# Two-layer decoder, second layer: a down product and half a query projection take another place in TensorE's queue; last norm, root and store by halves of 128 rows

## Chip, core and metric

One core of one Trainium2 chip runs the whole program in one launch. The metric is the device time of one execution in microseconds (us). The granted clock of TensorE is told in parts of its full speed: 1.00 is 2.4 GHz, 0.50 is 1.2 GHz.

## What is computed

Two decoder layers over x of 8 batch elements, 256 rows, 256 columns, all in f32. Each layer is three blocks with a residual and a layer norm behind each. The first layer (multi-query attention, cross attention, a block of attention and a mixture of eight experts by token) is not touched. The second layer is:

```python
x = layernorm(x + ssm(x))              # y[t] = tanh(a)*y[t-1] + b*x[t]; y @ w_out.T + b_out
x = layernorm(x + xattn(ctx, ctx, x))  # 16 heads of 16, queries from x, keys and values from ctx
x = layernorm(x + ffn(x))
# ffn, one expert for each batch element:
scores = x.mean(axis=1) @ Wr + br
e = argmax(scores)
h = relu(x @ W1[e] + b1[e])            # 256 -> 1024
out = h @ W2[e] + b2[e]                # 1024 -> 256
```

## The kernel before

Every engine has an instruction list of its own, written out by hand; semaphores join them. An engine works its list in order, so a wait holds back all that stands behind it.

The second layer is a loop over bodies b from -2 to 10 (`BODIES`), a software pipeline over the eight batch elements: body b holds the state-space block of element b+1, the attention of element b, the expert's choice and up product of element b-2 and the down product of element b-3. `has(c)` leaves out what lies outside 0 to 7. Bodies 3 to 6 therefore have all parts, bodies 0 to 2 no down product of an element behind them, body 7 and later no new x. On TensorE a body is four windows (`window`, line 1461), one for each quad of heads Q = 4b to 4b+3. A window holds: `score` of quad Q; `weighted` of quad Q-2 (probabilities by values); `before()`; some identity transposes in the first bodies (`awake_in`, line 1170); `scoreT` of quad Q-1 (scores again, transposed, with the row maxima subtracted); `turn_max` of quad Q (line 1145, the transposes of the row maxima); `after()`. `scoreT` writes the score banks that VectorE's maximum passes (`max_quad`, line 1961) read, so each of its halves waits for four of the eight passes of quad Q.

The first window of body b calls `a0` as `before()` and `b0` as `after()`. In the kernel before, `a0` holds, in this order: the transposes of x of element b+1 (`X3T`, line 1096, behind a wait for x from VectorE, line 1613); the router product of element b-2 (`ROUTE`, two products with 8 columns); the second half (f = 4 to 7) of the down product of element b-3 for its first 128 rows (`ffn_down(b-3, 0, 1)`; the first half was issued at the end of body b-1). `b0` holds the second half of the query projection of element b (`Q1H`) and half of the down product for the other 128 rows.

These products go to two banks of PSUM, `F_BANK`, by the parity of a tag: X3T, ROUTE and Q1H have even tags and take turns on one bank, DOWN0 and DOWN1 have odd tags and take the other. The list `fills1` (line 485) gives the order of fills; a fill waits (`FC.free`) until the fill before it on that bank is copied out. ScalarE copies X3T (line 1033) and Q1H (`masked_half`, line 1010, two activations); VectorE adds DOWN (line 1970) and reads ROUTE (line 1975). On ScalarE's list a body begins with the copy of X3T, then the exponentials of quad 4b-1 (line 1002), then the copies of Q1H.

At the end (body 10, element 7) VectorE adds the two down products as they come (line 1970), then does the statistics of both halves of 128 rows (line 1622), POOL the root (line 736, a power of -0.5 on 128 x 2), VectorE the scaling of both halves (line 1613), and SP one store of 256 KB (line 667).

Of the kernel before, what the change touches and what calls it, by code (L numbers as in the profile page):

```python
# [8 lines left out]
ALU = mybir.AluOpType  # L9
# [3 lines left out]
P = 128  # L13
B = 8
S = 256
D = 256
T2 = S // P
# [13 lines left out]
EPS = 1e-5  # L31
# [11 lines left out]
def build(nc, A, out):  # L43
    with ExitStack() as ctx:
# [37 lines left out]
        wv1, wk1, wq1, wo1 = (cw[:, 2 * i:2 * i + 2, :] for i in range(4))  # L82
# [9 lines left out]
        evens = sb("evens", [P, 1])  # L92
        odds = sb("odds", [P, 1])
# [5 lines left out]
        half = sb("half", [P, T2])  # L99
# [277 lines left out]
        def apart(eng):  # L377

            eng.nop(nofuse=True)
# [32 lines left out]
        def has(c):  # L412
            return 0 <= c < B
# [67 lines left out]
        def DOWN(c, t):  # L481
            return (DOWN0, DOWN1E if c == B - 1 else DOWN1)[t]
        BODIES = range(-2, B + 3)

        def fills1():

            order = [(0, K0H), (0, K1H), (0, V1)]
            for b in BODIES:
                for c, i in ((b + 1, X3T), (b - 2, ROUTE), (b, Q1H), (b - 3, DOWN(b - 3, 1)),
                             (b + 1, SSM), (b - 2, UP0),  # L490
                             (b - 2, UP(b - 2, 1)), (b - 1, PROJ1), (b - 2, UP2),
                             (b + 1, X4T), (b - 2, UP3), (b + 1, Q0H), (b - 1, X5T), (b - 2, DOWN0)):
                    if has(c):
                        order.append((c, i))
            return order
# [20 lines left out]
        def _(sp):  # L516
# [146 lines left out]
                sp.dma_start(c2, A["b2"][bass.ds(e, 1)].rearrange("b n -> (b n)").partition_broadcast(P)).then_inc(exW2_in, 16)  # L663

            def store_c(c):
                sp.wait_ge(f_out, c + 1)
                sp.dma_start(out[c:c + 1].rearrange("e (a p) n -> p (e a) n", p=P), xF[c % 2][:]).then_inc(out_done, 16)

# [20 lines left out]
            for b in BODIES:  # L689
# [10 lines left out]
                    x_load(b + 3)  # L700
                if b + 2 > 0 and has(b + 2):
                    mask_load(b + 2)
            sp.wait_ge(out_done, 16 * B)


        @block.gpsimd
        def _(g):
# [21 lines left out]
            g.wait_ge(const_in, 16 * 12)  # L729
            g.tensor_copy(lens[:], lens_i[:]).then_inc(len_ok, 1)  # L730
            g.wait_ge(len_ok, 1)

            def root(n, k):

                g.wait_ge(n.var, k)
                g.tensor_tensor(n.rstd[:], n.ve[:], half[:], ALU.pow).then_inc(n.root, 1)  # L736
# [75 lines left out]
            for b in BODIES:  # L812
                if has(b + 1):
                    g.wait_ge(x3_ok, b + 2)
                    residual(x3, bout[:], xb, x3b_ok)
                    root(nC, 2 * (b + 1) + 2)
                if has(b - 3):
                    root(nF, b - 2)
                if has(b - 2):
                    g.wait_ge(exW2_in, 32 * (b - 1))  # L820
                    residual(x5, experts[b % 2][3], rF[b % 2], f_r)
                if has(b - 1):
                    root(nA, b)
                if has(b + 1):
                    g.wait_ge(x4_ok, b + 2)
                    residual(x4, bo1[:], x4b[(b + 1) % 2], x4b_ok)
                if has(b + 2):
                    root(nC, 2 * (b + 2) + 1)
                if has(b + 3):
                    gather(b + 3)  # L830
# [3 lines left out]
        def _(a):  # L834
# [192 lines left out]
            masked_half(0, K0H, 0, kk, (bke, bko), (even, odd))  # L1027
            for b in BODIES:

                if has(b + 1):  # L1030
                    FC.full(a, b + 1, X3T)
                    for t in range(D2):
                        ins = a.activation(x3T[:, t, :], FC.ps(X3T)[:, t, :], ACT.Copy, scale=bvec[:, t:t + 1])  # L1033
                    FC.copy(ins, X3T)
                if quad(4 * b - 1):
                    exp_quad(4 * b - 1)
                if has(b):
                    masked_half(b, Q1H, 1, qq, (bqe, bqo), (evens, odds))

                if has(b):  # L1040
                    exp_quad(4 * b)
                if has(b - 2):
                    ffn_up(b - 2, 0)

                if has(b - 2):
                    ffn_up(b - 2, 1)
                if has(b):
                    exp_quad(4 * b + 1)
                if has(b - 2):
                    ffn_up(b - 2, 2)  # L1050

                if has(b + 1):
                    copy_w(FC, b + 1, X4T, x4T[:])
                if has(b - 2):
                    ffn_up(b - 2, 3)
                if has(b + 1):
                    masked_half(b + 1, Q0H, 0, qq, (bqe, bqo), (evens, odds))
                if has(b):
                    exp_quad(4 * b + 2)
                if has(b - 1):  # L1060

                    FC.full(a, b - 1, X5T)
                    for t in range(D2):
                        ins = a.activation(x5T[:, t, :], FC.ps(X5T)[:, t, :], ACT.Copy, accum_out=msum[:, t:t + 1])
                    FC.copy(ins, X5T)
# [3 lines left out]
        def _(pe):  # L1069
# [429 lines left out]

            def body(b):  # L1500
                def a0():
                    if has(b + 1):
                        pe.wait_ge(x3_ok, b + 2)
                        turn(FC, b + 1, X3T, x3)
                    if has(b - 2):

                        FC.out(pe, b - 2, X5T)
                        FC.free(pe, b - 2, ROUTE)
                        for d in range(D2):
                            ins = mm(FC.ps(ROUTE)[0:1, 0, 0:E], msum[:, d:d + 1], wr[:, d, :], d, D2)  # L1510
                        FC.fill(ins, ROUTE)
                    if has(b - 3):
                        ffn_down(b - 3, 0, 1)

                def b0():
                    if has(b):
                        halfT(b, Q1H, 1, wq1, x4T)
                    if has(b - 3):
                        ffn_down(b - 3, 1, 0)
# [65 lines left out]
        def _(v):  # L1585
# [380 lines left out]
            def down_out(c, t):  # L1966
                i = DOWN(c, t)
                v.wait_ge(f_r, c + 1)
                FC.full(v, c, i)
                FC.copy(v.tensor_tensor(rF[c % 2][:, t, :], FC.ps(i)[:, 0, :], rF[c % 2][:, t, :], ALU.add), i)  # L1970
# [13 lines left out]
            def add_ps(c, i, other, dst):  # L1984
                FC.full(v, c, i)
                FC.copy(v.tensor_tensor(dst, FC.ps(i)[:], other, ALU.add), i)  # L1986
                FC.out(v, c, i)

            def heads_after(Q):
                if quad(Q):  # L1990
                    add_max(HC, Q)
                if quad(Q - 2):
                    head_out(HC, Q - 2)
# [9 lines left out]
            for b in BODIES:  # L2003
# [7 lines left out]
                    pick(b - 2)  # L2011
                if has(b - 3):
                    down_out(b - 3, 0)
                heads_after(4 * b)
                if has(b + 1):

# [11 lines left out]
                if has(b + 1):  # L2028
                    v.wait_ge(x3b_ok, b + 2)
                    add_ps(b + 1, SSM, xb[:], r[:])  # L2030
                    stats(nC, 2 * (b + 1) + 1, 2 * (b + 1) + 1, r)
                if has(b - 3):
                    FC.out(v, b - 3, DOWN(b - 3, 1))
                    stats(nF, b - 3, b - 3, rF[(b - 3) % 2])

# [7 lines left out]
                if has(b + 1):  # L2043
                    need(v, x4b_ok, b + 1)
                    finish_norm(nC, 2 * (b + 1) + 1, r, x4, x4_ok)
                if has(b - 3):
                    need(v, out_done, 16 * (b - 4))
                    finish_norm(nF, b - 3, rF[(b - 3) % 2], xF[(b - 3) % 2], f_out)

# [85 lines left out]
```

## Time and profile before

| what | us |
| --- | --- |
| median of 3 runs | 1238.27 |
| lowest and highest run | 1234.82, 1238.38 |
| the profiled execution, its own time | 1235.51 |
| its span, from first to last instruction | 1233.7 |
| second layer's bodies 0 to 10 in it, from 864.8 | 368.9 |
| mean granted clock of the span | 0.97 |

Every row below is of the profiled execution; its span is 1.8 us shorter than its time. Times count from the start of the span. In an order of time a row gives start, duration, engine, line, what it writes from what it reads, and in brackets how long the engine was idle just before and which instruction ended that. A row with "x8" stands for eight instructions on end; one product of f32 blocks is two instructions.

### The profile page before, as it was taken

What the parts mean: (1) busy time and instruction counts of PE and PEld (TensorE: products, weight loads), DVE (VectorE), ACT (ScalarE), POOL (GpSimd) and SP (SyncE); (2) the same over time, 40 slices, a digit from 0 to 9 for tenths busy, and PEclk for the clock granted to TensorE, in tenths of its full rate; (3) what the DMA queues carried; (4) which work ended last, traced back from release to release, by engine and by line L of the source; (5) the groups of instructions that cost most, each with busy time, mean ns of one, the idle gap of its engine ahead of it and who ended that gap; (6) DMA issues with size and microseconds to landing.
All of it is one profiled execution on the core that took longest, in us unless ns stands there. A gap on an engine that the chain in (4) does not pass through costs nothing. (4 is left out here: it accounts for less than half of the span.)

```text
span 1233.7 us, 20736 instructions
## 1 busy us (share of the span) xinstructions
PE 1144.5 (93%) x7260; PEld 832.7 (67%) x7260; DVE 631.2 (51%) x2164; ACT 489.1 (40%) x1233; POOL 194.2 (16%) x261
## 2 busy tenths in 40 slices
PE   7999999999999999988999999996887999999986
PEld 6777877777777777665656655564555676667765
DVE  3255757565656656555411211124667777777641
ACT  4354535354545445323222222220344444454531
POOL 0101121211212112220100000004222222221000
PEclk9999999999999999999899999999788999999999
DMA  6101002020202020054311111112111333133222
GB/s 218 66 12 60 27 27 77 27 78 27 77 18 78 27 92 22 11 181 144 124 46 46 43 43 48 48 39 64 45 45 57 93 107 118 48 100 101 79 90 90
DMA packets 56055, 84.58 MB, mean 69 GB/s; under 512 B 9619, under 2 KB 38675, under 8 KB 54803
## 3 DMA queue, kind: packets, MB, share of 16 engines
q1 hardware_dynamic: 52882, 74.87, 18.6%
q0 software_dynamic: 3072, 8.39, 2.1%
q8 instruction: 61, 1.00, 0.3%
q14 instruction: 40, 0.32, 0.1%
HBM read 62.69 MB, written 20.55 MB: 67 GB/s over the span
## 5 line engine op out<-in xcount | busy, mean ns | idle before, releaser
L1071 PE MATMUL bank<-s_w,s_tT 128*128 x312 | 140.5, 593 | 0.6 <-ACT s_tT L975 0.6
L1002 ACT ACTIVATE s_w<-bank,s_mcol 128x256 f32<-128x256 f32 x256 | 97.0, 489 | 77.9 <-PE bank L1071 77.6
L1961 DVE CUSTOM_DVE_ANT_0 s_w<-bank,s_ki 128x256 f32<-128x256 f32 x256 | 90.6, 419 | 13.8 <-PE bank L1071 13.7
L1071 PEld LDWEIGHTS bank<-s_w,s_tT 128*128 128x128 f32 x312 | 56.2, 190 | 56.7 <-issue 56.7
L1071 PE MATMUL bank<-s_xT,s_wq 128*128 128x256 f32 x336 | 86.6, 401 | 3.4 <-ACT s_xT L860 2.3
L842 ACT ACTIVATE s_probs<-bank,s_nmax 128x256 f32<-128x256 f32 x128 | 59.5, 471 | 74.2 <-DVE s_nmax L1786 74.2
L1786 DVE TENSOR_REDUCE s_nmax<-bank 128x2 f32<-128x512 f32 x64 | 44.0, 687 | 61.1 <-PE bank L1071 61.0
L1071 PEld LDWEIGHTS bank<-s_xT,s_wq 128*128 128x128 f32 x336 | 64.3, 202 | 15.4 <-issue 4.0
L1071 PE MATMUL bank<-s_probsT,s_V 128*128 128x256 f32 x256 | 69.1, 393 | 2.9 <-ACT s_probsT L908 1.4
L1071 PE MATMUL bank<-s_KT,s_QT 128*128 128x256 f32 x256 | 66.6, 384 | 1.1 <-ACT s_probs L842 1.1
L1834 DVE TENSOR_REDUCE s_nmp_e<-bank 128x2 f32<-128x512 f32 x64 | 39.8, 685 | 43.3 <-PE bank L1071 43.3
L1071 PE MATMUL bank<-s_wo,s_OT 128*128 128x256 f32 x256 | 60.4, 385 | 0.7 <-ACT s_OT L912 0.7
L1917 DVE TENSOR_TENSOR s_KTo<-bank,s_QTe 128x512 f32<-128x512 f32 x20 | 13.8, 692 | 86.2 <-ACT s_QTe L980 86.2
L1071 PEld LDWEIGHTS bank<-s_wo,s_OT 128*128 128x128 f32 x256 | 46.9, 190 | 11.2 <-issue 5.7
L1917 DVE TENSOR_TENSOR s_VmP<-bank,s_KTe 128x512 f32<-128x512 f32 x19 | 13.1, 691 | 78.2 <-ACT s_KTe L980 78.2
L1071 PEld LDWEIGHTS bank<-s_KT,s_QT 128*128 128x128 f32 x256 | 46.5, 190 | 9.1 <-issue 3.9
L1071 PEld LDWEIGHTS bank<-s_probsT,s_V 128*128 128x128 f32 x256 | 43.6, 190 | 12.4 <-ACT s_probsT L908 8.3
L1071 PE MATMUL bank<-s_probs,s_KTo 32*128 32x256 f32 x512 | 48.0, 421 | 4.0 <-DVE s_nmp_e L1961 2.6
L1071 PE MATMUL bank<-s_KTe,s_QTe 32*128 32x256 f32 x512 | 45.9, 408 | 4.9 <-ACT s_w L1002 2.8
L764 POOL DMA_INDIRECT rows_by_expert<-s_n,s_posu x32 | 32.1, 1002 | 111.3 <-DVE s_posu L1754 104.0
L867 ACT ACTIVATE s_probs<-bank 128x512 f32<-128x512 f32 x32 | 17.4, 594 | 74.6 <-PE bank L1071 74.6
L1795 DVE TENSOR_SCALAR s_probs<-s_probs,s_rr 128x256 f32<-128x256 f32 x128 | 45.5, 398 | 2.3
(293 smaller groups left out, 2313.5 us busy)
## 6 DMA issues: line engine op xcount, KB each, us to landing
s_w<-in_w SPq DMA_DIRECT2D x24, 512.0 KB, 5.5
s_x<-rows_by_expert SPq DMA_DIRECT2D x39, 128.0 KB, 2.0
expert_out<-s_nT SPq DMA_DIRECT2D x39, 128.0 KB, 1.7
s_QT<-in_W SPq DMA_DIRECT2D x16, 256.0 KB, 3.4
s_OT<-in_W SPq DMA_DIRECT2D x4, 1024.0 KB, 6.1
s_w<-in_W SPq DMA_DIRECT2D x16, 256.0 KB, 3.2
s_w<-in_W SPq DMA_DIRECT2D x4, 1024.0 KB, 5.9
s_cT<-in_cT SPq DMA_DIRECT2D x14, 256.0 KB, 3.2
```

What stands on the lines that cost most here:

```text
L764: g.indirect_dma_start(rows_d, bass.IndirectOffsetOnAxis(ap=posu[:, j:j + 1], axis=0), n2[:, t, :], None).then_inc(scattered, 16)
L842: ins = a.activation(probs[i % 3][:, t, :], sc_ps[i % 2][:, t, :], ACT.Exp, bias=nmax[:, i % 4, t:t + 1], accum_out=rs0[:, i % 3, t:t + 1])
L867: ins = a.activation(ring0[4 * (Q % 2) + g], hs_ps[g][:], ACT.Exp)
L1002: ins = a.activation(ring1[4 * (Q % 2) + g][:, t, :], hs_ps[g][:, t, :], ACT.Exp, bias=mcol[:, c, t:t + 1])
L1071: return pe.matmul(o, l, rh, start=(k == 0), stop=(k == n - 1))
L1786: v.tensor_reduce(nmax[:, i % 4, :], sc_ps[i % 2][:], AX.X, ALU.max, negate=True).then_inc(smax, 1)
L1795: ins = v.tensor_scalar(probs[k % 3][:, t, :], probs[k % 3][:, t, :], rr0[:, k % 3, t:t + 1], None, ALU.mult)
L1834: ins = v.tensor_reduce(nmp[Q % 2][:, :, 32 * g + spare], hs_ps[g][:], AX.X, ALU.max, negate=True)
L1917: v.tensor_tensor(hid[s % 2], bank[3 + 2 * (s % 2)][:].rearrange("p a b -> p (a b)"), gate[s % 2], ALU.mult).then_inc(b_hid, 1)
L1961: ins = v.tensor_tensor_reduce(junk[g][:, t, :], hs_ps[g][:, t, :], mask1[:], -1.0, BIG, ALU.add, ALU.min, nmp[Q % 2][:, t, 32 * g + spare ...
```

## The change

On TensorE, for bodies with a down product behind them and a new x (3 to 6), `ffn_down(b-3, 0, 1)` is issued at the start of `a0`, ahead of the transposes of x and the router product. For bodies 0 to 2 the query's second half (`Q1H`) is issued there instead of in `b0`; ScalarE's two copies of it move ahead of the copy of X3T and of the exponentials of quad 4b-1, and the order of fills says the same. From body 7 on TensorE's order is unchanged.

For the last element the norm goes by halves: VectorE does sum, statistics, scaling of the first 128 rows, then of the other 128; POOL does one root of 128 x 1 for each; SP stores each half (128 KB) by itself. The other elements keep the norm of both halves and the one store.

```diff
-                for c, i in ((b + 1, X3T), (b - 2, ROUTE), (b, Q1H), (b - 3, DOWN(b - 3, 1)),
+                for c, i in ((b, Q1H) if b < 3 else (B, Q1H), (b + 1, X3T), (b - 2, ROUTE),
+                             (b, Q1H) if b >= 3 else (B, Q1H), (b - 3, DOWN(b - 3, 1)),
...
             def store_c(c):
+                if c == B - 1:
+                    for t in range(T2):
+                        sp.wait_ge(f_out, c + 1 + t)
+                        sp.dma_start(out[c, t * P:(t + 1) * P, :], xF[c % 2][:, t, :]).then_inc(out_done, 16)
+                    return
...
-            sp.wait_ge(out_done, 16 * B)
+            sp.wait_ge(out_done, 16 * (B + 1))
...
+            def root_of(n, k, t):
+
+                g.wait_ge(n.var, k)
+                g.tensor_tensor(n.rstd[:, t:t + 1], n.ve[:, t:t + 1], half[:, t:t + 1], ALU.pow).then_inc(n.root, 1)
...
-                if has(b - 3):
+                if has(b - 3) and b - 3 < B - 1:
                     root(nF, b - 2)
+                if b - 3 == B - 1:
+                    for t in range(T2):
+                        root_of(nF, b - 2 + t, t)
...
             for b in BODIES:
 
+                if has(b) and b < 3:
+                    masked_half(b, Q1H, 1, qq, (bqe, bqo), (evens, odds))
                 if has(b + 1):
                     FC.full(a, b + 1, X3T)
...
-                if has(b):
+                if has(b) and b >= 3:
                     masked_half(b, Q1H, 1, qq, (bqe, bqo), (evens, odds))
...
                 def a0():
+                    if has(b - 3) and has(b + 1):
+                        ffn_down(b - 3, 0, 1)
+                    if has(b) and b < 3:
+                        halfT(b, Q1H, 1, wq1, x4T)
                     if has(b + 1):
                         pe.wait_ge(x3_ok, b + 2)
                         turn(FC, b + 1, X3T, x3)
...
-                    if has(b - 3):
+                    if has(b - 3) and not has(b + 1):
                         ffn_down(b - 3, 0, 1)
 
                 def b0():
-                    if has(b):
+                    if has(b) and b >= 3:
                         halfT(b, Q1H, 1, wq1, x4T)
...
+            def last_norm(t):
+
+                c, n = B - 1, nF
+                src, dst = rF[c % 2][:, t, :], xF[c % 2][:, t, :]
+                FC.out(v, c, DOWN(c, t))
+                if t == 0:
+                    v.wait_ge(out_done, 16 * (c - 1))
+                v.bn_stats(n.st[:, t, :], src).then_inc(n.stats, 1)
+                v.wait_ge(n.stats, c + t + 1)
+                apart(v)
+                v.bn_aggr(n.mv[:, t, :], n.st[:, t, :]).then_inc(n.mean, 1)
+                v.wait_ge(n.mean, c + t + 1)
+                v.tensor_scalar(n.ve[:, t:t + 1], n.mv[:, t, 1:2], EPS, None, ALU.add).then_inc(n.var, 1)
+                v.wait_ge(n.root, c + t + 1)
+                v.tensor_scalar(dst, src, n.mv[:, t, 0:1], n.rstd[:, t:t + 1], ALU.subtract, ALU.mult).then_inc(f_out, 1)
...
                 if has(b - 3):
                     down_out(b - 3, 0)
+                if b - 3 == B - 1:
+                    last_norm(0)
                 heads_after(4 * b)
...
-                if has(b - 3):
+                if b - 3 == B - 1:
+                    last_norm(1)
+                if has(b - 3) and b - 3 < B - 1:
                     FC.out(v, b - 3, DOWN(b - 3, 1))
                     stats(nF, b - 3, b - 3, rF[(b - 3) % 2])
...
-                if has(b - 3):
+                if has(b - 3) and b - 3 < B - 1:
                     need(v, out_done, 16 * (b - 4))
                     finish_norm(nF, b - 3, rF[(b - 3) % 2], xF[(b - 3) % 2], f_out)
```

## Rows read from the trace of the kernel before

**Rows 1.** Busy time by stage, bodies 3 and 4: us, engines, clock, DMA, GB/s

```profile
core 0: us, PE busy (x) PEld busy (x) DVE busy (x) ACT busy (x) POOL busy (x), PEclk, DMA share, GB/s
977.81:1020.27 42.46, 39.63 (x306) 28.61 (x305) 30.57 (x126) 19.58 (x52) 11.21 (x15) 0.92 0.30 94
1020.27:1061.70 41.43, 38.59 (x305) 27.88 (x304) 30.56 (x126) 19.57 (x52) 11.20 (x15) 0.96 0.32 98
```

**Rows 2.** TensorE's waits, second layer: total us, times, longest

```profile
PE bank L1096 <- DVE s_x L1613: 16.7, 9, 3.8
```

**Rows 3.** TensorE's order of time, start of body 4

```profile
1024.85 0.66 PE L1096 MATMUL bank<-s_ident,s_x 128*128 128x128 f32 x4 [1.81 <-DVE s_x L1613]
1026.53 0.24 PE L1071 MATMUL bank<-s_wr,s_msum 128*1 128x8 f32 x4 [1.02 <-ACT s_tT L1033]
1026.70 3.54 PE L1071 MATMUL bank<-s_w,s_wo 128*128 128x256 f32 x8
...
1031.34 0.44 PE L1145 MATMUL bank<-s_ident,s_nmp_e 128*128 128x128 f32 x2
1031.62 1.03 PE L1071 MATMUL bank<-s_xT,s_wq 128*128 128x256 f32 x4
1032.48 1.89 PE L1071 MATMUL bank<-s_w,s_wo 128*128 128x256 f32 x8
```

**Rows 4.** Busy time by stretch, three stretches with their granted clock

```profile
859.80:873.30 13.50, 10.48 (x46) 7.08 (x50) 9.80 (x31) 3.36 (x7) 8.14 (x10) 0.50 0.31 90
924.00:926.80 2.80, 2.08 (x16) 1.44 (x16) 1.79 (x12) 1.07 (x3) 0.00 (x0) 1.00 0.00 0
1027.00:1030.40 3.40, 3.40 (x12) 2.25 (x14) 1.05 (x9) 0.00 (x0) 2.76 (x5) 0.50 0.35 98
```

**Rows 5.** VectorE's order of time, body 4, last maximum pass of quad 16

```profile
1027.47 0.08 DVE L1961 DVE_READ_ACCUMULATOR2_ANT s_nmp_e<- 128x1 f32 x1
```

**Rows 6.** TensorE's order of time, body 1, half a score product behind maxima

```profile
925.85 1.13 PE L1071 MATMUL bank<-s_probs,s_KTo 32*128 32x256 f32 x8 [0.15 <-DVE s_nmp_e L1961]
926.91 0.44 PE L1145 MATMUL bank<-s_ident,s_nmp_e 128*128 128x128 f32 x2
```

**Rows 7.** TensorE's order of time, start of body 3

```profile
982.40 0.96 PE L1096 MATMUL bank<-s_ident,s_x 128*128 128x128 f32 x4 [1.81 <-DVE s_x L1613]
...
989.90 0.44 PE L1145 MATMUL bank<-s_ident,s_nmp_e 128*128 128x128 f32 x2
```

**Rows 8.** ScalarE's order of time, body 4, exponentials and a copy of Q1H

```profile
1031.45 3.03 ACT L1002 ACTIVATE s_w<-bank,s_mcol 128x256 f32<-128x256 f32 x8 [5.07 <-PE bank L1071]
...
1034.77 0.62 ACT L1010 ACTIVATE s_QTo<-bank,s_bqo,s_odds 128x256 f32<-128x256 f32 x1
```

**Rows 9.** TensorE's order of time, bodies 0 and 2

```profile
866.86 1.11 PE L1096 MATMUL bank<-s_ident,s_x 128*128 128x128 f32 x4
...
943.05 0.66 PE L1096 MATMUL bank<-s_ident,s_x 128*128 128x128 f32 x4 [1.82 <-DVE s_x L1613]
...
947.81 0.69 PE L1145 MATMUL bank<-s_ident,s_nmp_e 128*128 128x128 f32 x2
948.29 1.91 PE L1071 MATMUL bank<-s_xT,s_wq 128*128 128x256 f32 x4
```

**Rows 10.** VectorE's, POOL's and SP's order of time, the end

```profile
1225.60 0.43 DVE L1970 TENSOR_TENSOR s_wvm<-bank,s_wvm 128x256 f32<-128x256 f32 x1 [3.03 <-PE bank L1071]
1226.06 0.75 DVE L1622 BATCH_NORM_STATS2 s_nf_st<-s_wvm 128x6 f32<-128x256 f32 x2
1227.45 0.70 POOL L736 TENSOR_TENSOR s_nf_rstd<-s_nf_ve,s_half 128x2 f32<-128x2 f32 x1 [9.59 <-DVE s_nf_ve L1630]
1228.25 0.74 DVE L1613 TENSOR_SCALAR s_wom<-s_wvm,s_nf_mv,s_nf_rstd 128x256 f32<-128x256 f32 x2 [0.89 <-POOL s_nf_rstd L736]
1229.02 0.40 SPq L667 DMA_DIRECT2D out<-s_wom  x1
```

**Rows 11.** DMA issues: times, KB each, median us to landing

```profile
expert_out<-s_nT SPq DMA_DIRECT2D x39, 128.0 KB, 1.7
out<-s_wom SPq DMA_DIRECT2D x4, 256.0 KB, 2.2
```

## What was predicted, before any run of the changed kernel

> **What bounds the kernel now.** I read the table of busy time by stage first, then the list of waits, then TensorE's order of time inside one stage. TensorE is the busiest engine by far, so the question is where it is idle, and whether what it does there runs at full clock. The diff touches only the second layer, which runs as loop bodies of about 41 us each; of bodies 3 to 6, in which every branch of the loop is active, the first two stand in the rows: TensorE is busy 38.6 of 41.4 us in body 4 at a mean granted clock of 0.96, in body 3 at 0.92; bodies 5 and 6 repeat body 4 [rows 1]. So there are some 2.9 us of waiting in each and a short stretch at half clock. The list of waits says which wait it is: 16.7 us in nine waits of the transposes of x (line 1096) for VectorE's write of x [rows 2].
>
> In order of time, body 4 shows the place [rows 3]. The last attention product ends near 1023.0. TensorE then waits 1.81 us for x, transposes it (0.66), waits 1.02 us for ScalarE to copy the result out of the same bank, does the router product (0.24), and only then the remaining half of the first down product: eight instructions in 3.54 us. The same eight take 1.89 us in the middle of the same body [rows 3]. They are slow because the clock fell: 1027.0 to 1030.4 is granted 0.50, that is 1.2 of 2.4 GHz, after the two waits [rows 4]. Behind them stand the second score product and the transposes of the row maxima, which start at 1031.34; VectorE, ScalarE and the query projection follow from those. VectorE had the maxima ready at 1027.55 [rows 5]. So the down product is on the path here, at half clock, while a wait of nearly its own full-clock length stands just ahead of it.
>
> **Part one, bodies 3 to 6: the down product goes into the wait.** It needs only the hidden tile and the second weights, for which its first half already waited in the body before, and it accumulates in the other bank (odd tag), so neither the transposes of x (even tag) nor their copy hold it. Started at 1023.0 it ends at about 1024.9, where the transposes of x now start at 1024.85 [rows 3]: the transposes slip by 0.1 us or less. The router product keeps its place behind the copy, so the expert's choice and the weight loads on SP come no later.
>
> What is late next: the score product's two halves each need four of VectorE's eight maximum passes, and these end at 1027.55, 2.70 us after the transposes of x start [rows 3, 5]. From the start of a second half behind such a wait to the transposes of the maxima are 1.06 us [rows 6]. The transposes would thus start 0.05 + 2.70 + 1.06 = 3.8 us after those of x. Now they start 7.50 (body 3) and 6.49 us (body 4) after them [rows 3, 7]; bodies 5 and 6 repeat body 4 with 6.41 and 6.22. That gives 3.7 + 2.7 + 2.6 + 2.4 = 11.4 us, if the clock stays up. Behind it nothing else stands still: ScalarE's eight exponentials (3.03 us) start with the score product and end before the next one, which comes a projection (1.03) and a down product (1.89) later [rows 3, 8]; SP's key loads start on that same product and move along.
>
> If the clock falls all the same, the stretch looks like body 2, where the score product runs at half clock: 4.76 us from the transposes of x to those of the maxima, and the projection behind it 1.91 instead of 1.03 us [rows 3, 9]. Then the gain is 2.7 + 1.7 + 1.6 + 1.4 = 7.4 less up to 0.9 in each for the projection: 4 to 7 us. Which of the two? After the change one wait of 1.02 us and one of some tenths remain where there were 1.81 and 1.02. A stretch with waits of about that size, 924.0 to 926.8, kept the clock at 1.00 [rows 4]; body 4's did not. It is nearer to the first, but not clear of it. I take a fall in one or two of the four, each at about 1.7 us (half of 3.4): 11.4 - 2.4 = **9 us**, ends 4 and 11.4.
>
> **Part two, bodies 0 to 2: the query's second half ahead of x.** These bodies have no down product, so the four instructions of Q1H (1.03 us at full clock, 1.91 at half [rows 3, 9]) go first, with ScalarE's two copies (0.45 us apart and 0.62 long, about 1.1 us [rows 8]) moved ahead of the copy of x and of the exponentials. Q1H and the transposes of x share the even bank: the transposes now wait for those copies. In body 2 x comes at 943.05 after a 1.82 us wait from about 941.2; Q1H plus copies and hand-overs end at 943.4 to 943.5, so x slips 0.4 us, and the 1.91 us behind the maxima are gone [rows 9]. What is next late is the exponentials, which begin with the score product and must be over before the next one's second half; they let about 1 of the 1.5 us through. Body 1 is built alike (the same 1.81 us wait, then the clock at 0.50). In body 0 x is already there at 866.86 and the clock is at half: Q1H 1.9, copies 1.1 and hand-overs 0.2 push the transposes by 3.2 us [rows 8, 9], of which 1.9 come back behind the maxima and some by four filler transposes: a loss of 0.3 to 1.0 us. The sum: 0.7 lost and twice 1.0 to 3.0 gained (3.0 where the fall goes away), **2 us** gained as the middle, ends -0.5 and 5.
>
> **Part three, the end.** The last norm handles both halves of 128 rows together after the second sum, which starts at 1225.60: two statistics passes from 1226.06, the root on POOL at 1227.45 (0.70), the two scalings from 1228.25, the store at 1229.02 [rows 10]. By halves, the first half is ready where VectorE begins its idle time of 3.03 us for TensorE's second down product [rows 10]. Its norm takes about 2.1 us (from 1226.06 to the second scaling's start is 2.6, less the second half's passes), so it hides in those 3.03; if it did not, it would stand ahead of the second sum on VectorE and cost what sticks out. On the path stay one statistics pass less (half of 0.75: 0.37) and one scaling less (half of 0.74: 0.37): 0.75 us. POOL's root is a 128x2 operation of 0.70; for 128x1 no row exists. It lies between half of that and the whole, and I take the whole, since an operation on two columns can hardly be bound by them. The extra waits on VectorE hold back only the second sum, which is due later; on SP and POOL nothing is queued behind the second store and root, and one more issue of 0.40 us on SP lies ahead of the second half. The last store has 128 KB instead of 256: stores of these sizes land in 1.7 and 2.2 us [rows 11], 0.5 us less, against 0 if the shorter issue buys nothing. Sum **1.2 us**, ends 0.7 and 1.6.
>
> Those landing times also bear on a page that speaks against halves: "DMA: Bandwidth & Descriptors" of the Trainium skill, section "Rules for kernel authors", advises joining small transfers into one large one, and its section "Anatomy of one DMA" gives a fixed 2.0 us and 436 GB/s. By that the 128 KB store would be an estimated 0.3 us shorter, and part three 1.0 us; the first store's fixed part lies beside TensorE's work here, so the advice would not turn the sign.
>
> **The sum.** 9 + 2 + 1.2 = 12.2 us. The profiled execution took 1235.5 us (span 1233.7 and 1.8 around it), so it would take 1223.3. The median of the runs shown is 1238.27, the lowest 1234.82; the profiled one is nearer to the lowest, so the median would be between 1223.3 and 1226.1. I forecast **1224 us**.
>
> **Rivals.** (a) The clock falls in all four bodies as now: 5 for part one, 1 for part two, 1 for the end, so about 1229 to 1231. For it: the remaining 1.02 us wait and the DVE wait behind it lie close together. Against: the two long waits are no longer both there. (b) No fall in bodies 1 to 6: 11.4 + 5 + 1.2 = 17.6 us, about 1218. (c) Another engine takes over as bound: VectorE (30.6 of 41.4 us busy in a body [rows 1]) or the exponentials swallow half of part one: 4.5 + 1 + 1 = 6.5, about 1230. Against: VectorE's later work in a body starts on TensorE's results. (d) The change does not do what it says: if x moves back by as much as the filling takes, because its chain hangs on the attention products of the body before, the wait is only moved and 1.2 us remain: 1236. Against: the chain to x starts at VectorE's combination in the body before and does not touch the down product. (e) Slower: the fall lasts longer. In body 0 the clock is at 0.50 for 13.5 us on end [rows 4], where TensorE works in short pieces between waits. If bodies 3 to 6 came to that, each would lose half of the extra 6.7 to 10.1 us: 3.4 + 3 x 5.05 = 18.6, less the 5 + 2 + 1.2 gained: 10 us slower, 1246. It decides from a fall of about 8.4 us a body on. Against: behind the maxima comes dense work (a projection, 1.89 us of down product) that kept the clock up in every row there.
>
> **Chances.** Forecast (1220 to 1227) 0.48, (a) 0.19, (b) 0.15, (c) 0.06, (d) 0.07, (e) 0.05. About 0.3%, 3.7 us, is what a measurement of this kernel can tell from no change. Faster by more: the first four, 0.88; within: (d), 0.07; slower: 0.05. The range 1217 to 1232 takes in the forecast, (a), (b) and (c).
>
> **What would show it.** In the changed profile: eight down instructions in about 1.9 us directly ahead of line 1096 in bodies 3 to 6, and the 1.8 us wait there gone; transposes of the maxima about 3.8 us after those of x; bodies 3 to 6 about 39 us long; the granted clock of these rows above 0.96; in bodies 0 to 2 a new wait of line 1096 for the copies of Q1H; at the end two stores, and about 1.2 us less from the last matmul to the end. Wrong would be: 4.8 us instead of 3.8 with the clock at 0.50, or the 1.8 us wait standing behind the down product.

## The result, and the profile after

| | before | after |
| --- | --- | --- |
| median of 17 runs, us | 1238.85 | 1230.09 |
| lowest and highest, us | 1234.82, 1243.71 | 1227.12, 1240.76 |
| profiled execution and its span, us | 1235.51, 1233.7 | 1229.30, 1227.5 |

The ratio after to before is 0.9943, interval 0.9926 to 0.9960: 7 us faster, within 5.0 to 9.2 (the medians alone differ by 8.8). The forecast was 1224 against 1235.5 to 1238.3, a gain of 12 to 14 us. The sign and the order of size are right; the gain is about half of what was forecast.

The first view is the busy time by stage of the changed kernel (us, busy time and count of each engine, granted clock, DMA share, GB/s). The stretches are bodies 0 to 6, each from its first score product to the next one's, and the rest. Below it stand bodies 0 to 2 and the rest of the kernel before; its bodies 3 and 4 are in [rows 1].

```profile
865.41:901.11 35.70, 30.00 (x214) 20.35 (x215) 18.97 (x86) 12.56 (x29) 7.43 (x10) 0.79 0.11 31
901.11:939.38 38.27, 32.68 (x253) 21.15 (x253) 27.65 (x113) 15.68 (x40) 9.11 (x12) 0.91 0.14 40
939.38:980.84 41.46, 38.03 (x281) 25.48 (x281) 28.61 (x119) 20.38 (x54) 10.46 (x14) 0.84 0.29 91
980.84:1019.43 38.59, 37.57 (x305) 27.46 (x304) 31.13 (x126) 19.54 (x52) 11.33 (x15) 1.00 0.34 104
1019.43:1059.67 40.24, 39.22 (x306) 28.60 (x305) 30.72 (x126) 19.66 (x52) 11.21 (x15) 0.96 0.32 101
1059.67:1100.02 40.35, 39.33 (x305) 28.64 (x304) 31.12 (x126) 19.57 (x52) 11.33 (x15) 0.96 0.32 100
1100.02:1138.62 38.60, 37.58 (x305) 27.49 (x304) 30.42 (x126) 19.54 (x52) 7.16 (x10) 1.00 0.27 84
1138.62:1227.50 88.88, 74.49 (x505) 56.19 (x504) 37.10 (x154) 28.87 (x80) 9.07 (x13) 0.97 0.28 90
```

```profile
864.82:900.50 35.68, 30.06 (x214) 20.42 (x215) 19.61 (x86) 12.53 (x29) 7.87 (x10) 0.78 0.11 31
900.50:937.72 37.22, 30.99 (x252) 20.50 (x253) 27.11 (x113) 15.63 (x40) 9.02 (x12) 0.91 0.14 41
937.72:977.81 40.09, 36.20 (x280) 25.19 (x280) 28.45 (x119) 20.42 (x54) 10.46 (x14) 0.91 0.30 94
1144.27:1233.70 89.43, 74.50 (x505) 56.08 (x504) 36.65 (x153) 28.91 (x80) 8.64 (x12) 0.97 0.27 89
```

Body 3 went from 42.46 to 38.59 us and body 4 from 41.43 to 40.24 [rows 1]; bodies 3 to 6 together from 166.46 to 157.78, that is 8.68 less, against 9 forecast. Two of the four keep a fall of the clock (0.96), two have none (1.00). Bodies 1 and 2 went the wrong way: 38.27 and 41.46 us, where the same view of the kernel before has 37.22 and 40.09, together 2.42 more where 2 to 6 less was forecast. Body 0 is the same (35.68 before). The rest is 0.55 shorter (89.43 before), against 1.2.

TensorE's order of time at the start of body 4, the answer to [rows 3]:

```profile
1022.13 2.00 PE L1087 MATMUL bank<-s_w,s_wo 128*128 128x256 f32 x8
1024.02 0.66 PE L1112 MATMUL bank<-s_ident,s_x 128*128 128x128 f32 x4
1025.70 0.25 PE L1087 MATMUL bank<-s_wr,s_msum 128*1 128x8 f32 x4 [1.02 <-ACT s_tT L1049]
1025.92 2.25 PE L1087 MATMUL bank<-s_probs,s_KTo 32*128 32x256 f32 x16
1028.10 0.69 PE L1161 MATMUL bank<-s_ident,s_nmp_e 128*128 128x128 f32 x2
1028.58 1.91 PE L1087 MATMUL bank<-s_xT,s_wq 128*128 128x256 f32 x4
```

The down product takes 2.00 us in the place of the 1.81 us wait, which is gone. From the transposes of x to those of the maxima are 4.08 us here and 3.82 in the other three bodies (3.8 forecast). In body 4 the fall now begins late in the score product and lies mostly behind these transposes: the projection takes 1.91 instead of 1.03 us.

The same view at the start of body 2, the answer to [rows 9]:

```profile
941.81 1.62 PE L1087 MATMUL bank<-s_w 128*32 128x256 f32 x16
943.36 2.08 PE L1087 MATMUL bank<-s_xT,s_wq 128*128 128x256 f32 x4
946.64 0.63 PE L1112 MATMUL bank<-s_ident,s_x 128*128 128x128 f32 x4 [1.20 <-ACT s_QTo L1024]
...
951.75 3.53 PE L1087 MATMUL bank<-s_KTo,s_QTo 32*128 32x256 f32 x16 [0.98 <-ACT s_w L1016]
955.21 1.94 PE L1087 MATMUL bank<-s_w 128*32 128x256 f32 x16
```

The query half runs at half clock (2.08 us), then the transposes of x wait 1.20 us for ScalarE's copies out of the shared bank. They start 7.26 us after the body's start, 5.33 before: a slip of 1.9 us, not 0.4. The next score product (951.75) starts 12.37 us into the body. In the kernel before it starts 12.41 us in:

```profile
950.13 2.00 PE L1071 MATMUL bank<-s_KTo,s_QTo 32*128 32x256 f32 x16
```

So up to there the move gains nothing in body 2. What follows runs at half clock for another 10 us, and there the body falls 1.4 us behind. The stretches of low clock in bodies 1 and 2 of the changed kernel are, by the view of busy time by stretch:

```profile
925.40:932.20 6.80, 6.80 (x34) 4.58 (x30) 2.60 (x7) 2.46 (x7) 0.00 (x0) 0.52 0.07 19
942.30:945.70 3.40, 3.13 (x16) 1.40 (x8) 2.58 (x14) 0.23 (x1) 1.82 (x3) 0.51 0.37 114
949.00:959.00 10.00, 9.02 (x63) 4.94 (x56) 5.61 (x24) 3.02 (x8) 1.92 (x3) 0.50 0.35 105
```

They add up to 20.2 us; before it was one stretch of 6.8 us in each of these two bodies (907.4 to 914.2 and 945.0 to 951.8).

### The profile page after: what moved, and what is told of

It reads as the page before. It is cut to its first block and busy times, and to the rows that moved or that the text cites. A ratio compares the mean times of both kernels' runs of the same rounds, so it can differ in the third digit from the quotient of the medians.

```text
span 1227.5 us, 20740 instructions
## 1 busy us (share of the span) xinstructions
PE 1145.1 (93%) x7260; PEld 833.3 (68%) x7260; DVE 632.7 (52%) x2165; ACT 488.7 (40%) x1233; POOL 194.5 (16%) x262
## 5 line engine op out<-in xcount | busy, mean ns | idle before, releaser
L1854 DVE TENSOR_REDUCE s_nmp_e<-bank 128x2 f32<-128x512 f32 x64 | 39.8, 684 | 43.3 <-PE bank L1087 43.3
L1087 PE MATMUL bank<-s_probs,s_KTo 32*128 32x256 f32 x512 | 50.5, 417 | 3.8 <-DVE s_nmp_e L1981 2.4
```

The costliest lines, as they stand in the source:

```text
L1087: return pe.matmul(o, l, rh, start=(k == 0), stop=(k == n - 1))
L1854: ins = v.tensor_reduce(nmp[Q % 2][:, :, 32 * g + spare], hs_ps[g][:], AX.X, ALU.max, negate=True)
```

## The experiments

In all of them the first layer is as it was. The table has the stages of each profiled execution, in us; "1 + 2" and "3 to 6" are sums of body lengths. Ratios are to the kernel before as it ran beside the kernel in question, with 95% intervals. The stages are those of one execution each. "One store" was run once and has no ratio.

| kernel | ratio | body 0 | 1 + 2 | 3 to 6 | rest |
| --- | --- | --- | --- | --- | --- |
| before | 1 | 35.68 | 77.31 | 166.46 | 89.43 |
| full change | 0.9943 (0.9926 to 0.9960) | 35.70 | 79.73 | 157.78 | 88.88 |
| down product alone | 0.9944 (0.9927 to 0.9961) | 37.79 | 77.42 | 159.41 | 89.40 |
| query half alone | 1.0038 (1.0012 to 1.0064) | 40.56 | 84.60 | 163.44 | 89.39 |
| end alone | 1.0017 (1.0006 to 1.0029) | 39.46 | 77.42 | 166.56 | 88.82 |
| down product and end | 0.9930 (0.9910 to 0.9950) | 35.47 | 77.17 | 159.47 | 88.83 |
| full, query half in the other bank | 0.9912 (0.9892 to 0.9932) | 37.66 | 74.81 | 157.82 | 88.90 |
| full, wait for the copies filled | 0.9912 (0.9893 to 0.9931) | 33.44 | 81.71 | 157.78 | 88.83 |
| down product and end, filled | 0.9890 (0.9868 to 0.9913) | 39.37 | 77.44 | 154.50 | 88.83 |
| before, only filled | 0.9923 (0.9901 to 0.9945) | 35.65 | 78.18 | 159.26 | 89.39 |
| end, one store | - | 35.49 | 77.21 | 167.86 | 88.83 |
| query half alone, other bank | 0.9983 (0.9970 to 0.9995) | 37.67 | 76.87 | 166.82 | 89.45 |
| both corrections | 0.9866 (0.9847 to 0.9885) | 37.49 | 76.84 | 154.47 | 88.84 |
| both, start filled too | 0.9851 (0.9831 to 0.9871) | 36.90 | 76.88 | 154.45 | 88.88 |

**The parts, one by one.** The down product alone:

```diff
                 def a0():
+                    if has(b - 3) and has(b + 1):
+                        ffn_down(b - 3, 0, 1)
                     if has(b + 1):
...
-                    if has(b - 3):
+                    if has(b - 3) and not has(b + 1):
                         ffn_down(b - 3, 0, 1)
```

> Only the down product of bodies 3 to 6 is moved ahead of x; the query half and the last norm are as before. Theory A (the down product is the whole gain, the query half gives part of it back): bodies 3 to 6 together 8 to 11 us shorter, bodies 0 to 2 as before, the time 8 to 10 us below before, ratio 0.992 to 0.993, which is better than the full change. Theory B (the query half is neutral in the mean, and the longer bodies 1 and 2 of the changed profile are one execution's clock): 6 us below before, about as far as the full change.

It took 0.9944: as far as the full change, not better. Theory A had 0.992 to 0.993, and theory B this number. By its stages, bodies 3 to 6 are 7.05 us shorter; three of the four have a fall here, as in the first of these two:

```profile
980.29:1020.52 40.23, 39.21 (x305) 28.58 (x304) 30.89 (x126) 19.68 (x52) 11.24 (x15) 0.96 0.32 100
1020.52:1059.12 38.60, 37.58 (x305) 27.51 (x304) 31.14 (x126) 19.57 (x52) 11.32 (x15) 1.00 0.33 105
```

So a body of this order takes 38.6 us without a fall and 40.2 to 40.3 with one. Body 0, which this kernel shares with the one before, took 2.1 us longer here, so the ratio alone does not decide between A and B; the next run does.

The query half alone (order of fills, ScalarE's copies and the product of bodies 0 to 2; down product and end as before):

```diff
                 def a0():
+                    if has(b) and b < 3:
+                        halfT(b, Q1H, 1, wq1, x4T)
                     if has(b + 1):
...
                 def b0():
-                    if has(b):
+                    if has(b) and b >= 3:
                         halfT(b, Q1H, 1, wq1, x4T)
```

> Only the query half of bodies 0 to 2 is moved ahead of x. Theory A: bodies 1 and 2 together 2 to 3 us longer, ratio 1.001 to 1.003. Theory B: no difference, ratio 0.999 to 1.001. The prediction: 2 us shorter, ratio 0.998.

1.0038 and an interval above 1: slower, some 5 us. Its first three bodies:

```profile
865.21:905.77 40.56, 35.50 (x214) 24.72 (x215) 19.06 (x86) 12.62 (x29) 7.44 (x10) 0.65 0.10 27
905.77:946.82 41.05, 35.29 (x253) 21.86 (x254) 27.09 (x113) 15.58 (x40) 9.02 (x12) 0.79 0.13 38
946.82:990.37 43.55, 40.07 (x281) 26.60 (x281) 28.64 (x119) 20.38 (x54) 10.47 (x14) 0.76 0.28 86
```

Bodies 1 and 2 take 84.60 us, at a clock of 0.79 and 0.76. In the kernels of the table that leave this half in its place and these bodies untouched, 1 + 2 lies within 77.17 to 77.44; with the half moved within the shared bank it is 79.73, 81.71 and 84.60. So the moved half costs time, as theory A has it: 1.5 to 7.9 us by the interval, where it named 2 to 3. The price is not paid in every execution: the 12 runs go from 1235.9 to 1254.0 us, those of the kernel before from 1235.1 to 1240.4, and the profiled one is among the slow half (1245.0).

> Only the last norm, root and store by halves. The prediction: 1.2 us from the second sum to the end, ratio 0.999. Rival (the last store's end does not come earlier with half the bytes): about 0.5 us, as in the profile of the changed kernel, where the second sum to the end of the span takes 7.57 us against 8.10.

The end alone (the diff of the change without `a0`, `b0`, the order of fills and ScalarE's copies) is 0.61 us shorter in its own stage, 88.82 against 89.43, as the rival said. Its ratio, 1.0017, is on the other side; its profiled execution has body 0 at 39.46 us where the same instructions took 35.68 in the kernel before. That a change of the last 8 us should cost time elsewhere is not shown, and why its runs were slower stays open. It warns that a ratio within 0.2% of 1 says little here.

> The down product and the end, without the query half. Theory A: 9 to 10 us below before, ratio 0.992, and below the full change by 2 to 3 us. Theory B: as the full change, ratio 0.994.

The down product and the end without the query half: 0.9930, between the two theories' numbers, slightly below the full change but within its interval; its bodies 1 and 2 are as before.

**The bank.** In bodies 0 to 2 the query half gets an odd tag, so it goes to the bank that the transposes of x do not use:

```diff
+        Q1HO = 17
...
-                for c, i in ((b, Q1H) if b < 3 else (B, Q1H), (b + 1, X3T), (b - 2, ROUTE),
+                for c, i in ((b, Q1HO) if b < 3 else (B, Q1H), (b + 1, X3T), (b - 2, ROUTE),
...
                     if has(b) and b < 3:
-                        halfT(b, Q1H, 1, wq1, x4T)
+                        halfT(b, Q1HO, 1, wq1, x4T)
```

> The full change, but in bodies 0 to 2 the query half is written to the other bank, so the transposes of x no longer wait for ScalarE's copies. Theory P (the shared bank is the price of the query half: a wait of 1.2 us ahead of the transposes of x in each of the three bodies, in the changed profile, and the clock falls that come with it): that wait is gone, bodies 0 to 2 take 110 to 113 us instead of 115.4, the time is 2 to 5 us below the full change and not above the kernel without the query half. Theory C (the loss comes from the place of the query half itself, whatever its bank): bodies 0 to 2 stay at 115 us or more.

0.9912, 3.1 thousandths or 3.8 us below the full change (the intervals overlap a little). Body 2's start, TensorE's order of time:

```profile
941.63 1.13 PE L1088 MATMUL bank<-s_xT,s_wq 128*128 128x256 f32 x4
943.51 0.66 PE L1113 MATMUL bank<-s_ident,s_x 128*128 128x128 f32 x4 [0.75 <-DVE s_x L1634]
945.19 0.24 PE L1088 MATMUL bank<-s_wr,s_msum 128*1 128x8 f32 x4 [1.02 <-ACT s_tT L1050]
```

The wait for the copies is gone; what is left is 0.75 us for x itself. Bodies 1 and 2 take 74.81 us, 2.5 less than in the kernel before; in the three other profiles with the half in this bank they take 76.84 to 76.88, 0.4 to 0.5 less.

> The query half of bodies 0 to 2 ahead of x in the other bank, nothing else moved. Against it stands the same move in the shared bank, ratio 1.0038. Theory P (the shared bank is the price): 2 to 4 us below before, ratio 0.997 to 0.998. Theory C (the place itself is the price): ratio above 1.000.

The same move with nothing else: 0.9983, interval below 1, against 1.0038 with the shared bank; these two intervals do not touch, and the 5.5 thousandths between them are more than the 2 that the end alone was off. So the shared bank made the move a loss, and theory C, which had a ratio above 1, falls. Theory P had 0.997 to 0.998: the place itself gains less than that, and a gain as small as this is not safe.

> The full change, with ten transposes of the identity in the wait for ScalarE's copies in bodies 0 to 2; they add about 1.1 us of work to a wait of 1.2 us. Theory K (the wait costs through the clock that falls after it): the granted clock of bodies 1 and 2 rises above 0.95 and bodies 0 to 2 get 2 to 5 us shorter, though the wait stays as long. Theory P without the clock (the delay of x itself is the price): bodies 0 to 2 as in the full change, 115 us, or longer.

```diff
                     if has(b + 1):
+                        if has(b) and b < 3:
+                            awake(FC.ps(1), 10)
                         pe.wait_ge(x3_ok, b + 2)
```

This does not decide. The runs took 0.9912, as good as the other bank, which speaks for the clock; but in the profiled execution, the slowest of its five, bodies 1 and 2 take 81.71 us with the clock at 0.91 and 0.84, not above 0.95, and bodies 0 to 2 together 115.15, as in the full change (115.43). How the price divides between the delay of x and the falls it brings is left open.

**The clock in bodies 3 to 6.** Eight transposes of the identity between the transposes of x and the router product, with the down product and the end as changed:

```diff
                         turn(FC, b + 1, X3T, x3)
+                        if has(b - 3):
+                            awake_in(WC, 4 * b, TURN, 8)
```

> The down product and the end, without the query half, and eight transposes of the identity in the 1.02 us wait between the transposes of x and the router product in bodies 3 to 6. Theory K: no fall of the clock in bodies 3 to 6, each takes 38.6 us as the bodies with a clock of 1.00 do, together 154.4 instead of 159.3, so 4 to 5 us below the same kernel without them. Rival: the falls come from elsewhere and bodies 3 to 6 stay at 159 us, or the transposes stand ahead of the score product and cost up to 4 x 0.1 us.

As theory K had it: all four bodies are at 1.00 and take 154.50 us together, against 159.47 without the eight. Two of them:

```profile
981.87:1020.48 38.61, 38.46 (x314) 28.31 (x313) 31.15 (x126) 19.58 (x52) 11.35 (x15) 1.00 0.33 104
1020.48:1059.08 38.60, 38.45 (x313) 28.30 (x312) 31.13 (x126) 19.57 (x52) 11.32 (x15) 1.00 0.34 105
```

And the kernel before with nothing moved, only transposes in both waits of bodies 1 to 6:

```diff
                     if has(b + 1):
+                        if 1 <= b < 7:
+                            awake_in(WC, 4 * b, TURN, 16)
                         pe.wait_ge(x3_ok, b + 2)
                         turn(FC, b + 1, X3T, x3)
+                        if 1 <= b < 7:
+                            awake_in(WC, 4 * b, TURN, 8)
```

> The kernel before with nothing moved; only transposes of the identity in the two waits around the transposes of x in bodies 1 to 6 (16 and 8). Theory K: the clock stays up in these bodies, the down product takes 1.89 instead of 3.54 us in its old place, bodies 3 to 6 take about 39.8 us each, together some 6 us less, the time about as good as the moved down product. Rival (the wait that was filled is the gain, not the clock): bodies 3 to 6 stay within 2 us of 166.5.

0.9923: as good as the whole change, without moving an instruction. In bodies 1 and 2 the filling did not keep the clock up (0.91 and 0.96), and they are 0.9 us longer; the gain is all in bodies 3 to 6. TensorE's order of time in body 4:

```profile
1022.26 1.96 PE L1170 MATMUL bank<-s_ident 128*128 128x128 f32 x16
1024.15 0.66 PE L1096 MATMUL bank<-s_ident,s_x 128*128 128x128 f32 x4
1024.65 1.04 PE L1170 MATMUL bank<-s_ident 128*128 128x128 f32 x8
1025.83 0.24 PE L1071 MATMUL bank<-s_wr,s_msum 128*1 128x8 f32 x4
1026.01 1.99 PE L1071 MATMUL bank<-s_w,s_wo 128*128 128x256 f32 x8
1027.93 1.16 PE L1071 MATMUL bank<-s_probs,s_KTo 32*128 32x256 f32 x16
1029.02 0.44 PE L1145 MATMUL bank<-s_ident,s_nmp_e 128*128 128x128 f32 x2
```

The down product is in its old place and takes 1.99 instead of 3.54 us [rows 3]; the bodies take 39.8 us at a clock of 1.00, 159.26 together. Two bodies of the same order without any filling, in the run of the query half alone, kept the clock at 1.00 too and took 39.87 and 39.80 us, so the transposes themselves cost nothing there. Of the bodies 3 to 6 of all profiles, the clock is at 1.00 in 16 of 16 that are filled, in 8 of 20 with the down product moved and nothing filled in these bodies, and in 2 of 20 in the old order. This splits the gain of bodies 3 to 6, taken in this order: keeping the clock up is worth 7.20 us (166.46 to 159.26), the better place another 4.76 (159.26 to 154.50, 1.2 for each body). The changed kernel had 8.68 of these 11.96.

**The end.** The halved norm with one store of 256 KB:

```diff
             def store_c(c):
                 if c == B - 1:
-                    for t in range(T2):
-                        sp.wait_ge(f_out, c + 1 + t)
-                        sp.dma_start(out[c, t * P:(t + 1) * P, :], xF[c % 2][:, t, :]).then_inc(out_done, 16)
+                    sp.wait_ge(f_out, c + 2)
+                    sp.dma_start(out[c:c + 1].rearrange("e (a p) n -> p (e a) n", p=P), xF[c % 2][:]).then_inc(out_done, 16)
                     return
...
-            sp.wait_ge(out_done, 16 * (B + 1))
+            sp.wait_ge(out_done, 16 * B)
```

> Only the last norm and root by halves, but one store of 256 KB after the second half instead of two of 128 KB; everything else as before. From the start of the second sum to the end of the span the kernel before takes 8.10 us, the halved norm with two stores 7.57. If the last store takes the same 4.7 us from issue to the end of the span whatever its size, this kernel takes about 7.15 (0.95 us less than before), and the two stores cost 0.4 us. If the halved store does land sooner, as predicted, this kernel takes 7.6 us or more.

From the second sum (1227.90) to the end of the span (1235.4) it takes 7.50 us, against 7.57 in the changed kernel and 8.10 before: neither 7.15 nor clearly 7.6, but the halved store shows no gain. SP's waits at the end show where the time goes. The kernel before, then the changed one (total us, times, longest):

```profile
SPq L44 <- PEq L44: 2.3, 1, 2.3
SPq L44 <- DMA out<-s_wom: 1.8, 1, 1.8
```

```profile
SPq L44 <- PEq L44: 3.1, 1, 3.1
SPq L44 <- DMA out<-s_wom: 1.4, 1, 1.4
```

The smaller store does land 0.4 us sooner, but SP then waits 0.8 longer for TensorE's sequencer in the closing of the program. With one store these waits are 1.8 for the store and 2.7 for the sequencer. In both kernels with halves the span thus ends about 7.5 us after the second sum, though the last store landed sooner in one; what sets the sequencer's part is not shown.

**The best version.** Both corrections, and then also 28 more identity transposes in the wait for x ahead of body 0:

```diff
-                            awake_in(FC, b + 1, X4T, 12)
+                            awake_in(FC, b + 1, X4T, 40 if b < 0 else 12)
```

> The full change with the query half in the other bank and eight identity transposes ahead of the router product in bodies 3 to 6. If both corrections add up: bodies 3 to 6 at 38.6 us each with a clock of 1.00, bodies 0 to 2 at 110 to 113 us, the time 1222 to 1224, ratio 0.986 to 0.988.

> The same, and 28 more identity transposes in the 3.8 us wait for x ahead of body 0. Body 0 took 33.4 us at a clock of 0.90, 35.7 at 0.78 and 40.6 at 0.65 in the profiles so far; with that wait filled its clock should rise to 0.9 or more and the time fall by 2 to 4 us, to 1219 to 1222. Rival: the transposes run past the arrival of x and hold it up, or the falls in body 0 come from other waits: no gain.

0.9866 and 0.9851 (medians 1220.90 and 1219.40 us): both are below the kernel before and the changed one. The two corrections add up: bodies 3 to 6 are at 154.5 us and the ratio is as expected, though bodies 0 to 2 take 114.3 us in the profile, the slowest of its four runs, and not 110 to 113. The last addition is not clear of the one before it, and body 0 does not show what was expected: it keeps a clock of 0.77 (0.77 without it) and takes 36.90 us. What moved is its start, 861.69 instead of 866.96 in the two profiles, and 3.9 of these 5.3 us are there before the added transposes: a product ahead of them (of s_wq and s_cT) starts at 836.25 instead of 840.18. From that product to body 0 are 25.4 us with the addition and 26.8 without it, but 25.4 and 25.6 in two other profiles without it, so a gain of the addition is not shown.

## Why the prediction was off, point by point

- **What bounds bodies 3 to 6** was read rightly: TensorE, with the down product at half clock behind a wait of its own length. Filling the two waits with transposes, and moving nothing, brought 7.2 us in these bodies.
- **Part one** held in its sum: 3.82 us from one set of transposes to the other against 3.8 (4.08 in body 4), x as early in body 4 as before (4.59 us in, 4.58 before), 8.68 us in bodies 3 to 6 against 9 with a fall left in two of the four. The end of 11.4 without any fall is 11.96. A fall costs 1.6 to 1.7 us as reckoned, but it comes mostly behind the transposes of the maxima and not over the score product. That there were two falls is partly luck: in the five kernels with the product moved and nothing filled in these bodies, 12 of 20 bodies have one, more than the one or two of four that were taken. And the prediction did not split the gain: of the 11.96, 60% is the clock and 40% the place, in the order given above.
- **Part two is the step that failed**: "2 us gained, ends -0.5 and 5". It was a loss of 2.4 us in the profile of the change and of about 5 us alone. By the profiles, 4.4 of the 5.4 us that are missing from the 12.2 are this term, the rest being 0.3 in part one and 0.65 in part three. (Its own terms, 0.7 lost and twice 1.0 to 3.0 gained, add up to 1.3 to 5.3; the stated ends do not follow from them.) The prediction named the shared bank and the wait it makes, and put the slip at 0.4 us in bodies 1 and 2. In body 1 it was 0.44 (the transposes of x start 5.76 us into the body, 5.32 before), and the second score product came 2.8 us sooner in the body (9.58 us in, 12.40 before), so there the step was right that far. In body 2 the slip was 1.9: the clock was at half, which added 0.55 us in the product ahead (1.62 instead of 1.07) and 0.95 in the query half (2.08, against 1.13 in body 1), which had been priced at full clock. What the step had wrong, as far as the profiles show, is thus the clock: it reckoned each body with the falls that the trace of before showed, in their places. In the changed profile the fall of body 1 came 17 us later in the body, over dense work, and the body ended 1.05 us behind; in body 2 the clock was low for 13.4 us instead of 6.8. Why the falls came there is not shown. That the loss was more than chance, and that it hangs on the shared bank, the runs show: 1.0038 with that bank and 0.9983 with the other. How much of it is the delay of x and how much the clock stays open.
- **Body 0** was to lose 0.7 us and lost none in this profile: its transposes start 5.31 us into the body instead of 2.04, the slip of 3.3 us that was foreseen (3.2). Besides the 1.9 us of the projection, a wait of 1.13 us for the maxima ahead of their transposes, which the kernel before has at 869.96, took up the slip; the prediction did not count it.
- **Part three** was 0.55 to 0.61 instead of 1.2 us, below its lower end of 0.7. The engines' share was 0.95 (from the second sum to the store's issue 3.42 before, 2.47 after) against 0.75, chiefly as POOL's root on 128 x 1 takes 0.56 us instead of 0.70, which had been put at no gain. The store's landing gave 0.4, and 0.8 was lost in the closing wait for TensorE's sequencer, which the prediction did not look at. Of the advice in "DMA: Bandwidth & Descriptors" of the Trainium skill, section "Rules for kernel authors", to join small transfers, the runs show this: two stores or one made 7.57 and 7.50 us, so the second store neither cost nor gained here. The figures that the prediction took from the same page of the Trainium skill, section "Anatomy of one DMA", are given there for transfers that GpSimd issues, and these stores are issued by SP; measured, the 128 KB store landed 0.4 us sooner, where the estimate by those figures was 0.3.
- **The base.** The prediction set its sum against one execution of 1235.5 us, and forecast between that and the median. Of 17 runs the median is 1238.85; body 0 with the same instructions took 35.5 to 39.5 us in the profiles without the query half, and the profiled execution of before had one of the short ones. From the median of 17 the sum gives 1238.85 - 12.2 = 1226.65, so the forecast of 1224 was also too low by about 2.6 us for a reason that is not in the change.
- **The rivals.** The time of 1230.09 us lies where (a) and (c) put it, but by neither's mechanism. (a), a fall in all four bodies, and (b), none, each came half true in the changed profile: two and two. (c) and (d) did not happen: the down product filled the wait, and x came when it had. (e), longer falls, was set in the wrong bodies: body 2 had 13.4 us of low clock.

## What to carry to other kernels

Where TensorE waits for a microsecond or two and then works at half clock, price the clock apart from the wait: fill the wait with idle transposes first, which moves nothing and shows how much is the clock's; then see by stage whether the clock stayed up, as it did not in bodies 1 and 2 here. Before moving a product ahead of a wait, see whose bank it takes: a product that must be copied out before the awaited one may be written puts that copy on the path, and moving it to the other bank turned a loss of 4 thousandths into none (0.9983). Falls of the clock seen in one trace are not fixed points; here, a sum over several waits needed them as a chance in each body, not as rows.

## What the runs showed that was not expected

The same two waits at the same place of body 1, 0.98 and 0.15 us before and 0.97 and 0.15 after, kept the clock in one profile (1.00 from 924.0 to 926.8 [rows 4]) and lost it in the other (0.52 from 925.4 on). So did the waits of 1.8 to 1.9 and 1.02 us in the old order of bodies 3 to 6: the clock fell behind them in all four bodies of the kernel before, and stayed at 1.00 in bodies 5 and 6 of the query half alone. Transposes of the identity in these waits kept it at 1.00 in bodies 3 to 6 each time, and 24 of them in each of bodies 1 to 6 make the kernel before 9.5 us faster (0.9923). Body 0, which all kernels but those with a moved query half have in common, took from 35.5 to 39.5 us with clocks of 0.79 to 0.70, more than the whole effect that was to be measured in bodies 1 and 2.
